# Loading and ordering of the first steps in a gated cross-attention kernel (mLSTM with an int8 feed-forward layer)

## The chip, the cores and the metric

One core of one Trainium2 chip. The metric is the device time of one execution in microseconds (us), the median over several executions; lower is better.

## The reference, cut to what matters

```python
# x, ctx_1024: (32, 256, 256) f32; 8 heads of 32; gains g_xattn, g_ffn: one number each
x = x + tanh(g_xattn) * xattn(layernorm(x), ctx, ctx, igate_kernel, igate_bias, fgate_kernel, fgate_bias, norm_weight)
x = x + tanh(g_ffn) * ffn(layernorm(x), rhs)

def xattn(q, k, v, ...):
    qkv = concatenate([q, k, v]); ig = qkv @ igate_kernel + igate_bias; fg = qkv @ fgate_kernel + fgate_bias
    cs = cumsum(log_sigmoid(fg)); log_D = where(tril, cs[s] - cs[t] + ig[t], -inf)
    D = exp(log_D - max_t(log_D)); C = (q @ k.T / sqrt(32)) * D
    h = (C / (max(abs(sum_t(C)), exp(-max)) + 1e-6)) @ v
    return layernorm over each head's 32 columns (h) * norm_weight

def ffn(lhs, rhs):          # both rounded to int8 with a scale by row of lhs and by column of rhs
    return (q_lhs @ q_rhs) * lhs_scale * rhs_scale
```

## The kernel before, in words

A batch is 256 rows of x and of ctx, two tiles of 128 partitions. The work is a software pipeline over 32 batches, written out by hand: every engine has its own function `step(k)`, a fixed list of calls, each for batch k plus an offset, and runs it for k from -10 to 35 (`run_steps`, L259). An engine works through its list strictly in order; semaphores hold it until its operands are there. So steps -10 to -1 are a prologue in which only the stages with a positive offset do anything, and what stands early in a list can hold up everything behind it. `run_steps` can call setup functions ahead of named steps.

The stages that matter here, in the order of the data:

- SP issues all DMAs (L271 to L385). Ahead of its steps it loads x and the transposed context kT of batches 0 to 3, the identity (`consts[:, 0:P]`), the two gains, the gate kernels and the gate biases (`w_in`, `gate_bias`; L285 to L296), the other constants, the int8 weights and the norm weights. Ahead of step -5 `exponent_constants` (L303) loads `arg_lhs` and `arg_rhs`, twice each for two parities. In step k it loads x of batch k+13 (once the q rows of k+9 have freed the slot), kT of k+9, ctx of k+7, spreads q of k+2 into blocks (`q_blocks`, L335), loads the residual of k, sends the exponent's operands of a pair of batches (`exponent_operands`, L308) and stores the output of k-3.
- ScalarE waits for the gains first (L508), takes their tanh and loads its function table. Then in step k, among others: `q_rows(k+9)` (L558, the layernorm of x), `keep_qT(k+8)` (L513, the transposed q out of PSUM), and, for a quad of four batches at a time, `keep_pre`, `keep_gates`, `gate_exp`, `gate_log`, `keep_cs`, `keep_a` (L579 to L622).
- VectorE: statistics and shifts of the layernorms (`x_stats`, `x_moments`, `both_shifts`), the gates' log-sigmoid (`gate_abs` L840 to `log_forget`), the running maximum of a quad (`scan_m_tile`, `_low`, `_high`, L891 to L906), the products of exponentials and scores (`product`, L823, three groups LOW, HIGH0, HIGH1 per batch), and in `int8_weights` (L746) the rounding of the feed-forward weights, ahead of step -1. `gate_abs(k+4)` stands in its list between `sum_squares(k-1)` and `product(k, LOW)`.
- GpSimd: decayed q and k, values, residuals, and the split of a quad's maxima into three bf16 parts (`split_first` to `split_third`, L437 to L461), which SP then sends as operands.
- TensorE (L1030 to L1279): `columns_q(k+9)` transposes the q rows, `gate_products(k+5)` (L1202) multiplies qT and kT of a quad by the gate weights into the bank `misc[1]`, `gate_rows` turns the result, `cumulative` makes the sums, and per batch `exponent` and `scores` for the three groups, `weighted_values`, `make_state`, `basis_rows`, `z_columns`, `linear`. `misc[1]` is also the bank of `linear`, so `gate_products(b)` waits for `lin_kept` of b-8.

Before the change `gate_products(k+5)` and `gate_rows(k+5)` stand around `basis_rows(k)`, ahead of `exponent(k+1, LOW)`; ScalarE has `keep_pre(k+4)` ahead of `round_rows` and `squares`, and `keep_qT(k+8)` ahead of `q_rows(k+9)`.

## Time and profile before

| what | us |
|---|---|
| median of 3 executions | 421.64 |
| lowest, highest | 419.97, 423.9 |
| the profiled execution | 414.46 |
| its span in the trace | 412.1 |

The profile is of one execution; its span leaves out 2.4 us around it. In the timelines each row has its start and duration in us from the span's start, the engine, the line of the kernel, the operation, out<-in with shapes, and how many instructions are merged (x2); in brackets stands how long the engine had been idle before it, and what released it. Rows with an x of 2 or more run from the first start to the last end.

### The profile page before, as it was taken

To read this page: it belongs to the slowest core of one execution; us is meant where nothing else is said; L and a number is where in the kernel's file an instruction comes from. 1 tells how busy PE (TensorE), PEld (TensorE's weight loads), DVE (VectorE), ACT (ScalarE), POOL (GpSimd) and SP (SyncE) were. 2 spreads that over 40 slices of the span, in tenths; PEclk is the share of its full clock that TensorE was granted. 3 is DMA by queue.
4 is the path that set the end of the run, shared out by engine and by line. 5 is a ranking of instruction groups with operands and counts; after the bars stand their busy time and mean duration, and the time that the engine had idled before them with its cause. 6 is when DMAs were issued, how large, how long until landed. Compare 5 with 4: busy or idle time off the path is not lost.

```text
span 412.1 us, 12191 instructions
## 1 busy us (share of the span) xinstructions
PE 328.7 (80%) x4044; PEld 242.5 (59%) x4044; DVE 306.3 (74%) x886; ACT 280.9 (68%) x723; POOL 245.9 (60%) x264
## 2 busy tenths in 40 slices
PE   0364389898789879888989889888988898999921
PEld 0233257676567667666767667666766665777710
DVE  1423627787799679977799779967888679998972
ACT  1755246796688678867788668767856666878761
POOL 7003222874687647955588467855677568976563
PEclk9999999999999999999799989998989999999965
DMA  5676765441444555455425644444434331433202
GB/s 175 186 205 198 227 216 153 131 135 46 138 134 157 159 159 157 128 164 157 123 65 168 177 136 146 157 134 132 133 93 114 110 103 44 108 101 106 79 26 76
DMA packets 53550, 55.19 MB, mean 134 GB/s; under 512 B 9896, under 2 KB 44940, under 8 KB 53260
## 3 DMA queue, kind: packets, MB, share of 16 engines
q1 hardware_dynamic: 53488, 54.42, 44.3%
q8 instruction: 32, 0.52, 0.6%
q14 instruction: 30, 0.25, 0.2%
HBM read 36.63 MB, written 8.39 MB: 109 GB/s over the span
## 4 chain that ended last, share of the span: by engine, by line
PE 31%; DVE 27%; issue 17%; ACT 8%; DMA 5%; POOL 4%; DVEq 1%; POOLq 0%; ACTq 0%
PE qk_ps L1112 7%; DMA x_in<-x 5%; PE ub_ps L1178 4%; PE misc L1214 4%; DVE z_amax L970 3%; DVE lin L993 3%; PE u_ps L1138 3%; DVE z_scale L976 3%; DVE c_sb L829 3%; PE misc L1162 3%; ACT z L575 3%; DVE f_st L784 2%; DVE h_var L952 2%; DVE ss L943 2%; DVE r_st L811 2%
## 5 line engine op out<-in xcount | busy, mean ns | idle before, releaser
L1112 PE MATMUL qk_ps<-q_blk,kT 128*128 128x256 f32 (+1 forms) x512 | 101.6, 389 | 0.7 <-DVE c_sb L829 0.7
L1112 PEld LDWEIGHTS qk_ps<-q_blk,kT 128*128 128x128 f32 (+1 forms) x512 | 66.9, 168 | 16.6 <-DVE c_sb L829 3.2
L480 POOL TENSOR_TENSOR y<-y,w_head 128x512 f32<-128x512 f32 x32 | 40.9, 1279 | 54.6 <-DVE y L961 54.6
L829 DVE TENSOR_TENSOR c_sb<-d_sb,qk_ps 128x512 f32<-128x512 f32 x96 | 65.1, 679 | 3.9 <-ACT d_sb L549 2.9
L549 ACT ACTIVATE d_sb<-arg_ps 128x512 f32<-128x512 f32 x96 | 56.7, 591 | 5.0 <-PE arg_ps L1092 3.0
L1138 PE MATMUL u_ps<-c_sb,v_row 64*32 64x64 f32 (+1 forms) x2048 | 48.7, 225 | 1.6 <-DVE c_sb L829 1.6
L1073 PE MATMUL misc<-consts,q_row 128*128 128x128 f32 x128 | 24.0, 320 | 30.0 <-ACT q_row L565 20.1
L409 POOL TENSOR_TENSOR q_dec<-q_row,decay_col 128x256 f32<-128x256 f32 x32 | 19.7, 617 | 46.2 <-PE misc L1165 42.8
L1138 PEld LDWEIGHTS u_ps<-c_sb,v_row 64*32 64x32 f32 (+1 forms) x2048 | 34.5, 108 | 14.6 <-DVE c_sb L829 1.8
L488 POOL TENSOR_TENSOR res<-res,y 128x512 f32<-128x512 f32 x32 | 40.8, 1275 | 2.5
L401 POOL TENSOR_TENSOR res<-res,lin 128x512 f32<-128x512 f32 x32 | 40.7, 1271 | 2.2 <-DVE lin L993 2.2
L470 POOL TENSOR_TENSOR v_row<-c_in 128x496 f32<-128x496 f32 x32 | 32.5, 1014 | 14.7 <-DMA c_in<-ctx 14.7
L1178 PE MATMUL ub_ps<-consts,u_sb 128*128 128x132 f32 x256 | 39.5, 301 | 0.7 <-ACT u_sb L525 0.7
L1073 PEld LDWEIGHTS misc<-consts,q_row 128*128 128x128 f32 x128 | 17.9, 165 | 36.0 <-issue 26.0
L575 ACT ACTIVATE z<-res,shift,rstd 128x256 f32<-128x256 f32 x64 | 34.8, 595 | 3.4 <-DVE shift L803 3.4
L1178 PEld LDWEIGHTS ub_ps<-consts,u_sb 128*128 128x128 f32 x256 | 33.5, 201 | 5.6 <-issue 2.6
L431 POOL TENSOR_SCALAR z_q<-z_round 128x512 bf16<-128x512 f32 x32 | 19.9, 621 | 27.3 <-ACT z_round L690 27.2
L565 ACT ACTIVATE q_row<-x_in,shift,rstd 128x256 f32<-128x256 f32 x64 | 34.7, 594 | 0.2 <-DVE shift L803 0.2
L803 DVE SCALAR_TENSOR_TENSOR shift<-mv,rstd 128x4 f32<-128x4 f32 x44 | 19.5, 444 | 17.0 <-ACT rstd L543 16.6
L525 ACT ACTIVATE u_sb<-u_ps 128x512 f32<-128x512 f32 x32 | 19.1, 595 | 18.3 <-PE u_ps L1138 18.2
L690 ACT ACTIVATE z_round<-z,z_inv 128x256 f32<-128x256 f32 x64 | 28.7, 497 | 3.6 <-DVE z_inv L983 3.4
L993 DVE SCALAR_TENSOR_TENSOR lin<-misc,z_scale,gain_row 128x256 f32<-128x256 f32 x64 | 27.7, 475 | 3.3 <-PE misc L1198 3.3
(114 smaller groups left out, 724.8 us busy)
## 6 DMA issues: line engine op xcount, KB each, us to landing
x_in<-x SPq DMA_DIRECT2D x32, 256.0 KB, 3.4
kT<-ctx_T SPq DMA_DIRECT2D x32, 256.0 KB, 3.6
c_in<-ctx SPq DMA_DIRECT2D x32, 256.0 KB, 4.5
q_blk<-qT SPq DMA_DIRECT2D x128, 64.0 KB, 2.9
res<-x SPq DMA_DIRECT2D x32, 256.0 KB, 3.1
out<-res SPq DMA_DIRECT2D x32, 256.0 KB, 2.2
arg_rhs<-c_rhs SPq DMA_DIRECT2D x2, 912.0 KB
arg_rhs<-parts SPq DMA_DIRECT2D x48, 8.0 KB, 2.1
```

The source lines that it names most:

```text
L401: pool.tensor_tensor(rows, rows, lin[:, :, :], ALU.add).then_inc(out_done, 1)
L480: pool.tensor_tensor(y_rows, y_rows, w_head[:, :].unsqueeze(1).to_broadcast([P, T, E]), ALU.mult).then_inc(y_weighted, 1)
L488: pool.tensor_tensor(res[:, b.n % SLOTS], res[:, b.n % SLOTS], y_rows, ALU.add)\
L549: act.activation(d_sb[:, i], arg_ps[:, :, :], ACT.Exp).then_inc(exp_done[i], 1)
L565: rows = act.activation(q_row[:, b.n % LONG, t], x_in[:, b.n % SLOTS, t], ACT.Identity, bias=shift[:, OF_X, t:t + 1], scale=rstd[:, OF_X, ...
L575: rows = act.activation(z[:, t], res[:, b.n % SLOTS, t], ACT.Identity, bias=shift[:, OF_RES, t:t + 1], scale=rstd[:, OF_RES, t:t + 1])
L829: dve.tensor_tensor(c_sb[:, i], d_sb[:, i], qk_ps[(b.n + i) % 2][:, :, :], ALU.mult)\
L993: last = dve.scalar_tensor_tensor(lin[:, t], product_rows[:, t], z_scale[:, b.n % 2, t:t + 1], gain_row[:, :], ALU.mult, ALU.mult)
L1073: last = pe.transpose(misc[0][:, c:c + P], q_row[:, g.n % LONG, t, n * P:(n + 1) * P], ident)
L1112: return pe.matmul(bank[keys, heads], kT[:, b.n % KSLOTS, n, t, keys], q_blk[:, b.n % BLOCKS, :, c:c + HALF], start=True, stop=True)
L1138: last = pe.matmul(u_ps[DH * h:DH * (h + 1), t * HG + n, i0:i0 + HALF], v_row[keys, b.n % SLOTS, t, c:c + DH], c_sb[keys, i, n * HPG + h, ...
L1178: last = pe.matmul(ub_ps[:, t, n * UW:(n + 1) * UW], u_sb[:, i, :], basis[n], start=True, stop=True)
```

## The change

- x, ctx and the output lie in memory by partition (`b p t e`), so that one row of a DMA is 2 KB and not two of 1 KB. Gains, biases and gate kernels are laid out on the host in one block `small` (128 x 99), loaded by the second DMA of all. The norm weights come spread over the partitions, rhs by partition.
- SP loads kT of batches 0 to 3 each one place later; the int8 weights are loaded ahead of step -8, the exponent's constants ahead of step -6, with `arg_rhs` once. VectorE copies it for the other parity (`copy_exponent_constants`, ahead of step -2).
- `int8_weights` of VectorE moves from ahead of step -1 to ahead of step -4, `keep_int8_weights` from 0 to -2; TensorE's `weight_columns` and `int8_weight_rows` to -5 and -4.
- The key half of the first quad's gate products runs ahead of TensorE's step -6 (`first_gate_keys`).
- The three parts of the first quad are made by VectorE (`split_first_quad`), right behind `scan_m_high`; later quads stay with GpSimd, whose `split_third` moves ahead of `values`.
- TensorE's `gate_products(k+5)` moves behind `scores(k+1, LOW)`, keys first, and `gate_rows(k+5)` behind `scores(k+1, HIGH0)`. ScalarE's `keep_pre` moves behind `exponentials(k, LOW)`, `keep_gates` behind `exponentials(k, HIGH0)`, and `q_rows(k+9)` ahead of `keep_qT(k+8)`.
- `exponent_operands` sends each part as it is made, instead of waiting for all three.

```diff
@@ loads
-            load(x_rows, x_in, x_loaded, zero)
+            load(x, x_in, x_loaded, zero)
+            sp.dma_start(small_in[:, :], small).then_inc(small_loaded, 16)
             sp.dma_start(consts[:, 0:P], c_f32[:, 0:P]).then_inc(ident_in, 16)
-            load_keys(zero)
-            sp.dma_start(g_in[:, 0:1], g_xattn.partition_broadcast(P)).then_inc(gains_in, 16)
-            sp.dma_start(g_in[:, 1:2], g_ffn.partition_broadcast(P)).then_inc(gains_in, 16)
             for b in range(1, SLOTS):
-                load(x_rows, x_in, x_loaded, zero + b)
-                load_keys(zero + b)
-            sp.dma_start(w_in[:, :, 0:NH], ig_kernel.rearrange("(c p) h -> p c h", p=P)).then_inc(gate_in, 16)
-            sp.dma_start(w_in[:, :, NH:], fg_kernel.rearrange("(c p) h -> p c h", p=P)).then_inc(gate_in, 16)
-            sp.wait_ge(preset, 1)
-            for m in range(QUAD):
-                for n, bias in ((0, ig_bias), (NH, fg_bias)):
-                    sp.dma_start(gate_bias[32 * m + n:32 * m + n + NH, :], bias.rearrange("(h a) -> h a", a=1))\
-                      .then_inc(gate_in, 16)
+                load(x, x_in, x_loaded, zero + b)
+                load_keys(zero + (b - 1))
+            load_keys(zero + (SLOTS - 1))
             sp.dma_start(consts[:, P:], c_f32[:, P:]).then_inc(consts_in, 16)
...
             def exponent_constants():
+                sp.dma_start(arg_rhs[:, 0], c_rhs.bitcast(BF16)).then_inc(arg_in, 16)
                 for parity in range(2):
                     sp.dma_start(arg_lhs[:, parity], c_lhs.bitcast(BF16)).then_inc(arg_in, 16)
-                    sp.dma_start(arg_rhs[:, parity], c_rhs.bitcast(BF16)).then_inc(arg_in, 16)
...
                 if b.n == 0:
-                    sp.wait_ge(arg_in, 4 * 16)
+                    sp.wait_ge(arg_in, 3 * 16)
+                    sp.wait_ge(arg_copied, 1)
+                wait(sp, arg_made[HIGH1], b + -3)
                 for p in range(PARTS):
                     sp.wait_ge(part_done[p], quad_of(b).count())
-                wait(sp, arg_made[HIGH1], b + -3)
-                for p in range(PARTS):
                     sp.dma_start(arg_rhs[ROW_M + p:ROW_M + p + 1, slot].rearrange("o n g i -> o n (g i)"),
...
-            run_steps(step, before={-5: exponent_constants})
+            run_steps(step, before={-8: int8_weights, -6: exponent_constants})
@@ ScalarE
-            act.wait_ge(gains_in, 2 * 16)
+            act.wait_ge(small_loaded, 16)
...
+                q_rows(k + 9)
                 keep_qT(k + 8)
-                q_rows(k + 9)
                 keep_u(k + -1)
                 keep_cs(k + 3)
                 keep_q_decT(k)
-                keep_pre(k + 4)
                 keep_a(k + 3)
                 round_rows(k + -3)
                 squares(k + -1)
                 exponentials(k, LOW)
-                keep_gates(k + 4)
+                keep_pre(k + 4)
                 norm_floor(k + 1)
                 neg_m127(k + 2)
                 norm_squared(k + -1)
                 exponentials(k, HIGH0)
+                keep_gates(k + 4)
@@ VectorE
+            def copy_exponent_constants():
+                dve.wait_ge(arg_in, 3 * 16)
+                dve.tensor_copy(arg_rhs[:, 1].rearrange("k n g i -> k (n g i)"),
+                                arg_rhs[:, 0].rearrange("k n g i -> k (n g i)")).then_inc(arg_copied, 1)
+
+            def after_first_scan():
+                copy_exponent_constants()
+                keep_int8_weights()
...
+            def split_first_quad(b):
+                if b.n == 0:
+                    dve.wait_ge(m_scanned, 1)
+                    dve.tensor_copy(parts[:, 0], a_m[:, :]).then_inc(part_done[0], 1)
+                    dve.wait_ge(part_done[0], 1)
+                    dve.tensor_tensor(rest[:, :], a_m[:, :], parts[:, 0], ALU.subtract).then_inc(rest_done, 1)
+                    dve.wait_ge(rest_done, 1)
+                    dve.tensor_copy(parts[:, 1], rest[:, :]).then_inc(part_done[1], 1)
+                    dve.wait_ge(part_done[1], 1)
+                    dve.tensor_tensor(parts[:, 2], rest[:, :], parts[:, 1], ALU.subtract).then_inc(part_done[2], 1)
...
                 scan_m_high(k + 3)
+                split_first_quad(k + 3)
                 norm_positive(k + -1)
                 x_moments(k + 10)
...
-            run_steps(step, before={-7: gate_weights, -1: int8_weights, 0: keep_int8_weights})
+            run_steps(step, before={-7: gate_weights, -4: int8_weights, -2: after_first_scan})
@@ TensorE
+            def gate_part(src, slots, b, weights, **ends):
+                for n in range(HG):
+                    for m in range(QUAD):
+                        last = pe.matmul(misc[1][32 * m:32 * (m + 1), 0:S], w_gate[:, weights + n, :],
+                                         src[:, (b.n + m) % slots, n].rearrange("p t i -> p (t i)"),
+                                         start=ends["start"] and n == 0, stop=ends["stop"] and n == HG - 1)
+                return last
+
+            def gate_keys(b):
+                if b.n == 0:
+                    pe.wait_ge(dve_setup, 2)
+                for m in range(QUAD):
+                    wait_dma(pe, k_loaded, b + m)
+                wait_last(pe, (lin_kept, b + -8), (a_kept, quad_of(b) + -1))
+                gate_part(kT, KSLOTS, b, HG, start=True, stop=False)
...
             def gate_products(b):
 
                 if starts_quad(b):
-                    if b.n == 0:
-                        pe.wait_ge(dve_setup, 2)
+                    if b.n > 0:
+                        gate_keys(b)
                     wait(pe, qT_kept, b + 3)
...
+                    gate_part(qT, LONG, b, 0, start=False, stop=True).then_inc(pre_made, 1)
...
-                gate_products(k + 5)
                 basis_rows(k)
-                gate_rows(k + 5)
                 exponent(k + 1, LOW)
                 scores(k + 1, LOW)
+                gate_products(k + 5)
                 exponent(k + 1, HIGH0)
                 scores(k + 1, HIGH0)
+                gate_rows(k + 5)
                 z_columns(k + -2)
                 decay_columns(k + 3)
                 exponent(k + 1, HIGH1)
 
-            run_steps(step, before={-2: weight_columns, -1: int8_weight_rows, 0: weights_kept})
+            run_steps(step, before={-6: first_gate_keys, -5: weight_columns, -4: int8_weight_rows, 0: weights_kept})
```

## Rows read from the trace of the kernel before

**Rows 1.** The page's part 4, shares of the chain by engine, whole span

```profile
PE 31%; DVE 27%; issue 17%; ACT 8%; DMA 5%; POOL 4%; DVEq 1%; POOLq 0%; ACTq 0%
```

**Rows 2.** Busy time by stretch: PE, PEld, DVE, ACT, POOL, PEclk, DMA share, GB/s

```profile
0.00:59.00 59.00, 24.68 (x138) 15.89 (x138) 19.71 (x84) 25.98 (x65) 17.20 (x20) 1.00 0.68 200
59.00:376.00 317.00, 284.55 (x3673) 213.40 (x3673) 262.43 (x736) 234.78 (x609) 210.37 (x227) 0.97 0.44 130
```

**Rows 3.** Chain of waits, 0 to 64 us: start, us, what

```profile
24.50 18.95 DMA x_in<-x
...
46.01 0.75 DVE w_head L750
...
54.64 3.40 PE misc L1214 x32
```

**Rows 4.** Timeline of ACT, 0 to 64 us: start, us, instruction, idle before

```profile
9.92 0.20 ACT L509 ACTIVATE g_tanh<-g_in 128x2 f32<-128x2 f32 x1 [7.91 <-DMA g_in<-g_ffn]
...
12.20 1.09 ACT L565 ACTIVATE q_row<-x_in,shift,rstd 128x256 f32<-128x256 f32 x2 [0.23 <-DVE shift L803]
...
14.56 0.60 ACT L518 ACTIVATE qT<-misc 128x512 f32<-128x512 f32 x1 [0.77 <-PE misc L1073]
...
26.17 1.08 ACT L565 ACTIVATE q_row<-x_in,shift,rstd 128x256 f32<-128x256 f32 x2
...
38.38 1.08 ACT L565 ACTIVATE q_row<-x_in,shift,rstd 128x256 f32<-128x256 f32 x2
...
47.26 1.08 ACT L565 ACTIVATE q_row<-x_in,shift,rstd 128x256 f32<-128x256 f32 x2
```

**Rows 5.** DMA issues and us to landing, windows 1.2:1.7 and 50.2:50.3

```profile
consts<-c_f SPq DMA_DIRECT2D x1, 64.0 KB, 2.6
...
arg_lhs<-parts SPq DMA_DIRECT2D x1, 24.0 KB, 3.2
```

**Rows 6.** Timeline of POOL, 0 to 64 us, first and last of the parts

```profile
37.38 0.61 POOL L441 TENSOR_SCALAR parts<-a_m 32x512 bf16<-32x512 f32 x1 [13.79 <-DVE a_m L889]
...
40.86 1.15 POOL L460 TENSOR_TENSOR parts<-rest,parts 32x512 bf16<-32x512 f32 x1
```

**Rows 7.** Timeline of DVE, 0 to 64 us

```profile
31.39 0.23 DVE L844 SCALAR_TENSOR_TENSOR f_abs<-gates 128x64 f32<-128x64 f32 x1 [5.25 <-ACT gates L593]
...
48.02 0.28 DVE L765 TENSOR_SCALAR rhs_spread<-consts,rhs_gain 128x128 f32<-128x128 f32 x1
...
49.32 0.43 DVE L770 TENSOR_SCALAR rhs_qT<-rhs_round 128x512 bf16<-128x512 f32 x1
...
60.56 0.69 DVE L829 TENSOR_TENSOR c_sb<-d_sb,qk_ps 128x512 f32<-128x512 f32 x1
```

**Rows 8.** The page's part 6, and SP's queue, timeline of 0 to 64 us

```profile
arg_rhs<-c_rhs SPq DMA_DIRECT2D x2, 912.0 KB
...
44.46 2.50 SPq L344 DMA_DIRECT2D q_blk<-qT  x4
...
50.27 0.59 SPq L327 DMA_DIRECT2D arg_lhs<-parts  x1
```

**Rows 9.** Chain of waits, 200 to 262 us, one quad's start

```profile
228.56 1.93 PE misc L1214 x32
230.49 1.10 PE ub_ps L1178 x8
231.59 0.39 PE misc L1226 x4
...
232.31 0.87 PE qk_ps L1112 x8
```

**Rows 10.** Timelines of PE and of DVE, 223 to 236 us

```profile
228.56 1.07 PE L1214 MATMUL misc<-qT,w_gate 128*32 128x256 f32 x16 [1.47 <-DVE lin L993]
...
232.33 0.17 DVE L929 TENSOR_TENSOR n_pos<-ub_ps,n_floor 128x16 f32<-128x16 f32 x1 [2.55 <-ACT sq L662]
...
233.50 0.67 DVE L829 TENSOR_TENSOR c_sb<-d_sb,qk_ps 128x512 f32<-128x512 f32 x1
```

More of the change, by code:

```diff
@@ L44, with flamingo_program @@
 GAIN_UNIT = 8.0
-def flamingo_program(nc, x, ctx, ctx_T, g_xattn, g_ffn, ig_kernel, ig_bias, fg_kernel, fg_bias, norm_weight, rhs,
-                     c_f32, c_bf16, c_lhs, c_rhs, out):
-    x_rows = x.rearrange("b (t p) e -> p b t e", p=P)
-    ctx_rows = ctx.rearrange("b (t p) e -> p b t e", p=P)
-    out_rows = out.rearrange("b (t p) e -> p b t e", p=P)
+SMALL = 3 + 6 * 2 * NH
+def flamingo_program(nc, x, ctx, ctx_T, small, norm_weight, rhs, c_f32, c_bf16, c_lhs, c_rhs, out):
     stack = ExitStack()
@@ L266, in dram, with slot_of @@
         def dram(rows, at):
-            return rows[:, at.n]
+            return rows[at.n].rearrange("p t e -> p (t e)")
+        def slot_of(tile, slot):
+            return tile[:, slot].rearrange("p t e -> p (t e)")
         block = stack.enter_context(nc.Block())
@@ L354, in load_ctx @@
                     wait(sp, v_made, b + -CSLOTS)
-                    load(ctx_rows, c_in, c_loaded, b)
+                    load(ctx, c_in, c_loaded, b)
             def load_kT(b):
@@ L365, in load_x @@
                     wait(sp, q_rows_done, b + -SLOTS)
-                    load(x_rows, x_in, x_loaded, b)
+                    load(x, x_in, x_loaded, b)
             def load_residual(b):
@@ L371, in load_residual @@
                     wait_dma(sp, stored, b + -SLOTS)
[L372 removed]
+                    load(x, res, res_loaded, b)
             def step(k):
@@ L437, in split_first @@
             def split_first(b):
-                if starts_quad(b):
+                if starts_quad(b) and b.n > 0:
                     pool.wait_ge(m_scanned, quad_of(b).count())
@@ L444, in split_rest @@
             def split_rest(b):
-                if starts_quad(b):
+                if starts_quad(b) and b.n > 0:
                     wait(pool, part_done[2], quad_of(b) + -1)
@@ L1316, in host_constants, with small_inputs @@
     return {"c_f32": c_f32, "c_bf16": bf16_bits(eye), "c_lhs": bf16_bits(lhs), "c_rhs": bf16_bits(rhs)}
-_INS = ['x', 'ctx_1024', 'g_xattn', 'g_ffn', 'L0_xattn_igate_kernel', 'L0_xattn_igate_bias',
-        'L0_xattn_fgate_kernel', 'L0_xattn_fgate_bias', 'L0_xattn_outnorm_weight', 'L0_ffn_rhs']
-_CONSTANTS = ['c_f32', 'c_bf16', 'c_lhs', 'c_rhs']
+def small_inputs(inputs):
+    small = np.zeros((P, SMALL), np.float32)
+    small[:, 0] = np.asarray(inputs["g_xattn"])[0]
+    small[:, 1] = np.asarray(inputs["g_ffn"])[0]
+    weights = small[:, 3:].reshape(P, 6, 2 * NH)
+    for n, gate in ((0, "igate"), (NH, "fgate")):
+        for m in range(QUAD):
+            small[32 * m + n:32 * m + n + NH, 2] = np.asarray(inputs[f"L0_xattn_{gate}_bias"])
+        weights[:, :, n:n + NH] = np.asarray(inputs[f"L0_xattn_{gate}_kernel"]).reshape(6, P, NH).transpose(1, 0, 2)
+    return small
 def kernel(**inputs):
```

80 lines of the change are left out of this document (38 added, 42 removed).

## The prediction

> **What bounds the kernel now.** I read the shares of the chain first, then busy time by stretch, then the chain and the timelines of the first 64 us, and last one quad of the middle. The chain of the whole span belongs to no single engine: TensorE 31%, VectorE 27%, and 17% that the profile calls issue [rows 1]. By stretch the kernel has three parts [rows 2]. From 0 to 59 us TensorE works 24.68 of 59 us, though the DMA engines are 68% busy: a prologue, in which everything waits for something. From 59 to 376 us TensorE works 284.55 of 317 us (90%) and VectorE 262.43 (83%): 32 steps of some 10 us. The last 36 us are a tail that the change leaves as it is. So time can be taken from the prologue, and in the middle only from the few bubbles.
>
> The prologue's chain [rows 3] is one long wait, the load of `x_in` issued at 24.50 that lands 18.95 us later, then `int8_weights` on VectorE from 46.01 on, and last the gate products of the second quad, 3.40 us directly ahead of the first exponent. Three more things stand in the timelines: ScalarE idles until 9.92 for the two gains, and the first `q_row` comes at 12.20 [rows 4]; the rounds of q rows take 2.79 us each (12.20 to 26.17, five rounds); and GpSimd needs from 37.38 to 42.01 for the three parts [rows 6].
>
> **The change part by part.** I write q(n) for the start of batch n's q rows on ScalarE; all times are in the profiled execution.
>
> *Small inputs as one block.* Twelve small DMAs (gains, gate kernels, biases) become one. The tanh now waits for the second DMA issued, at about 1.24 us. The nearest row in that place is the 64 KB of the identity, which landed 2.6 us after its issue there [rows 5]; so the tanh runs at 3.9 and not at 9.92. The rest of the way to q(0) is unchanged (2.28 us): q(0) at 6.2, 6.0 earlier. Bounds: nothing (if the block needed as long as the gains) to 6.2. Rows by partition halve the number of descriptors of every x, ctx and out transfer; in the middle no engine waits for one of them, so I cost that at nothing there, in the tail at most the 0.1 us by which a store could land earlier.
>
> *q_rows ahead of keep_qT.* ScalarE waits 0.77 us per round for TensorE's transposes [rows 4]. With the q rows first that wait falls, but the chain log, exponent, shift through VectorE becomes bare; I take 0.4 of the 0.77. Five rounds give 2.0: q(5) at 26.17 - 6.0 - 2.0 = 18.2. Bounds 0 to 3.9.
>
> *Key half early.* The 16 key products of the first quad run before step -6, while TensorE waits for q rows. Half of 3.40, so 1.7, leaves the path [rows 3]: the gates are 9.7 earlier now.
>
> *int8 weights early.* On VectorE the block takes 46.01 to 49.75, 3.7 us [rows 3, 7]. It now stands before step -4, from about 18.1 to 21.85, followed by the statistics of batch 6 (1.0). `gate_abs` of the first quad is queued behind both. It was at 31.39 [rows 7], would be at 21.7, and comes at 22.8: +1.1, so 8.6 earlier. In exchange the block no longer stands ahead of the first exponent.
>
> *First parts by VectorE.* They stand between the scan and `x_moments` of batch 7, so all of it is on VectorE's path to q(7). Nearest rows: 0.43 for a rounding of 128x512 to bf16, 0.69 for a two-input product of 128x512 [rows 7]; two of each are 2.2. Bounds: four times the 0.28 of the shortest row, 1.1, to GpSimd's own 4.6 [rows 6]. q(7) is 38.38 - 8.6 + 2.2 = 32.0, 6.4 earlier.
>
> *Constants once.* `arg_rhs` is 912 KB per copy [rows 8]; one of two goes, and VectorE copies 4096 bf16 per partition before step -2. The trace has no such copy. From 128 to 512 elements a single-input operation grows from 0.28 to 0.43 [rows 7], 0.39 ns per element: 0.28 + 3968 x 0.39 ns = 1.8 us, which I take. Bounds: 0.43 (the longer row itself) and 8 x 0.69 = 5.5. The wait for x of batch 8, which landed at 43.45, is gone, as its load no longer has 1.8 MB of constants directly ahead of it. q(8) is then 32.0 + 1.8 (copy) + 0.8 (two copies of the int8 weights, by the 0.43) + 1.0 (statistics) + 1.0 (log, exponent, shift; both estimates) = 36.6, against 47.26: 10.6 earlier.
>
> That load also holds up whoever is queued behind it: x_in landed after 18.95 us where 64 KB took 2.6 [rows 3, 5], although the DMA engines were only 68% busy [rows 2]. The change now issues it ahead of x of batch 7, which is the fourth rival below. The Trainium skill (DMA: Bandwidth & Descriptors, "Why a DMA increments its semaphore by 16 and not by 1") says that a copy is spread over the largest number up to 16 that divides its slowest dimension: 114 rows would use 6 engines, 19 rows each, and the others could not help. By that rule one load instead of two halves the hold-up and does not remove it, which speaks against this edit; no row shows the engines one by one.
>
> *To the first exponent.* Two ways lead there. TensorE: after q(8) come keep_qT of 7, the transposes of 8, q(9), keep_qT of 8 (now behind q(9), where it adds 1.1) and `make_state` of batch 0, some 6.2 us (q rows twice 1.1, keep_qT twice 0.6 [rows 4]; estimates: 1.1 from log to shift, 1.7 for `make_state`): 42.8. SP: after q(7) (end 33.1) three loads are issued (1.4 us), then the four q blocks and six operand DMAs; from the first of these to the last issue 5.8 us passed (44.46 to 50.27), and the last landed 3.2 later [rows 5, 8]: 33.1 + 1.4 + 5.8 + 3.2 = 43.5. SP is the later one, so 0.7 us of the copy's uncertainty is covered.
>
> *Gate products behind the first exponent.* In the first quad they come back behind it: VectorE's first product waits at `gate_abs` until the gates are there. 43.5 + 0.33 exponent + 0.87 scores + 3.40 gate products + 1.20 (second exponent and scores) + 0.39 gate rows + 0.7 (my estimate for ScalarE's copy and `gate_abs`) = 50.4, against 60.56 [rows 3, 7, 9]: 10.2 earlier, which I round to 10. That is the gain of the prologue.
>
> In the six later quads TensorE stands 1.47 us before the gate products, for `lin` of VectorE [rows 10], 8.8 in all. This wait falls. But what is late next? `gate_abs` stands in VectorE's queue ahead of the first product, and the gates now come only after the products, the second scores and the gate rows. TensorE is free at 228.56 - 1.47 = 227.1. With 0.5 for keep_qT behind the q rows, then 1.10 basis, 0.33, 0.87 scores, 1.93 products, 1.20 second exponent and scores, 0.39 rows and 0.7 on ScalarE and `gate_abs` [rows 9] the first product starts at 234.1, where it started at 233.50. VectorE's wait of 2.55 at `n_pos` only moves to `gate_abs`. What it does behind (h_var, second product) is then ready at once, so the 0.6 is mostly made good by the end of the step. I take 0 for these quads; bounds -1.47 and +0.6 each, and more in the third rival.
>
> **The sum.** 414.46 (span 412.1 and 2.4 around it) - 10.0 = 404.5. The median of the runs shown is 421.64, 7.2 above the profiled execution; since the gain is a piece of prologue and no percentage, I subtract it there too: 411.6.
>
> **The rivals.** (1) The gates' order costs: 0.6 per quad is not made good, six times 3.6 us: 415.2. For it speaks the working above; against it that VectorE has waits later in the quad. (2) The order pays: the 1.47 comes back six times, 8.8: 402.8. For it speaks TensorE's 90%; against it the gates' chain just worked out. (3) The other side: the new wait of VectorE at `gate_abs`, from its sum of squares (232.33 - 2.55 and some 0.9 of small work, so 230.7) to 234.0, 3.3 us, is no replacement of the old one but comes on top in each quad, because VectorE's queue with 83% cannot catch up. Six times 3.3 are 20, less 10: 431.6. It decides from 1.7 us per quad on. Against it: the old wait of 2.55 at `n_pos` in the same place must vanish at the same time. (4) The change does not do what it says for DMA: x of batch 7, issued at about 14.5 (end of q(3)) right behind the remaining constants, lands as late after its issue as x of batch 8 did, at 33.4, and not at about 25.5 (3 and half of the other 16 us). VectorE wants it at 24.4, but waits for the cumulative sums until 26 anyhow; at 33.4 all behind is 9 later and 1 of gain is left: 420.6. For it speaks the 18.95; against it the halved constants.
>
> **How the numbers follow.** Forecast 0.58, rival 1 0.17, rival 2 0.12, rival 4 0.08, rival 3 0.05. The likeliest gives 411.6. Its unknowns (q rounds, parts, copy, block) give about 3 us either way; the range 403 to 418 takes in rivals 1 and 2 and leaves out 3 and 4. A difference of about 1%, 4 us, can be told from none. Forecast, rivals 1 and 2 are faster by over 1%: 0.86 (a part of their tails lost to the middle); within 1% 0.09, slower 0.05.
>
> **What would show it.** In the profile after: the tanh at about 4 us and q(0) at 6; rounds of 2.4; the four part operations on VectorE in 2.2 us, the copy in 1.8; no wait of VectorE for `x_in` near batch 8; first exponent at 43 to 44, released by the operand DMAs; first `c_sb` product near 50.4; in the middle no TensorE wait for `lin` before the gate products, but a VectorE wait at `gate_abs` of about 3 us, and a quad as long as before (44 to 46 us). A quad longer or shorter by over 1 us, or a first product outside 48 to 54, would make the prediction wrong.

## The result and the profile after

The changed kernel takes 400.93 us (median of 4 runs, 397.5 to 403.01), the kernel before in the same comparison 420.81 (4 runs, 417.15 to 423.9): ratio 0.9547, 95% interval 0.944 to 0.9655. That is 20 us less. Ratios and intervals, here and below, compare the fast runs of both kernels alone (an execution over 1.5% above the fastest of its kernel counts as slow), while medians are of all runs. I had forecast 10 us less and a range that began at 403, 2 us above what was measured. The profiled execution took 397.5 us, against 414.46 before.

The shares of the chain and the busy time by stretch of the kernel after (columns as in [rows 1, 2]; the stretches are cut at the first exponent, and the tail of 35.5 us is left out):

```profile
span 394.5 us, 12154 instructions
...
PE 35%; DVE 23%; issue 16%; ACT 13%; DMA 5%; POOL 4%; SPq 2%; DVEq 1%; ACTq 0%; POOLq 0%
...
0.00:44.00 44.00, 16.62 (x102) 11.06 (x102) 22.60 (x89) 25.65 (x64) 12.55 (x14) 0.79 0.68 212
44.00:359.00 315.00, 289.21 (x3704) 213.75 (x3704) 255.26 (x735) 233.37 (x609) 210.50 (x229) 0.97 0.46 136
```

Against [rows 2] the prologue is 15 us shorter, but the middle stretch now also holds the gate products of the second quad (batches 4 to 7), which stood ahead of the first exponent before. VectorE is busy 255 us in it instead of 262, though it has nearly the same work there. That is the first sign of something I had not counted.

The chain of waits after, 0 to 56 us, beside [rows 3]: the load of x still leads it, now that of batch 7 with 12.77 us where it was that of batch 8 with 18.95, and `int8_weights` is no longer in it.

```profile
13.80 12.77 DMA x_in<-x
...
46.63 3.22 PE misc L1216 x32
```

ScalarE's and VectorE's timelines after, beside [rows 4, 7]:

```profile
3.76 0.20 ACT L501 ACTIVATE g_tanh<-small_in 128x2 f32<-128x2 f32 x1 [1.75 <-DMA small_in<-small]
...
6.04 1.09 ACT L557 ACTIVATE q_row<-x_in,shift,rstd 128x256 f32<-128x256 f32 x2 [0.23 <-DVE shift L802]
...
36.69 1.09 ACT L557 ACTIVATE q_row<-x_in,shift,rstd 128x256 f32<-128x256 f32 x2
```

```profile
21.34 0.19 DVE L843 SCALAR_TENSOR_TENSOR f_abs<-gates 128x64 f32<-128x64 f32 x1
...
26.60 0.75 DVE L783 BATCH_NORM_STATS2 f_st<-x_in 128x6 f32<-128x256 f32 x2 [3.42 <-DMA x_in<-x]
...
29.78 0.41 DVE L910 CAST parts<-a_m 32x512 bf16<-32x512 f32 x1
...
31.40 0.68 DVE L916 TENSOR_TENSOR parts<-rest,parts 32x512 bf16<-32x512 f32 x1
...
32.91 1.22 DVE L771 COPY arg_rhs<-arg_rhs 114x4096 bf16<-114x4096 bf16 x1
...
51.78 0.23 DVE L843 SCALAR_TENSOR_TENSOR f_abs<-gates 128x64 f32<-128x64 f32 x1 [7.95 <-ACT gates L583]
51.92 1.28 DVE L828 TENSOR_TENSOR c_sb<-d_sb,qk_ps 128x512 f32<-128x512 f32 x2
```

And TensorE, where the first exponent waits for the last operand DMA, as in the SP way of the forecast:

```profile
44.29 0.64 PE L1098 MATMUL arg_ps<-arg_rhs,arg_lhs 114*64 114x512 bf16 x1 [1.49 <-DMA arg_lhs<-parts]
```

**Where the time went.** The start of `exponent(i, LOW)` marks batch i on TensorE. It is read from the timeline of PE (L1087 before, L1098 after):

| batch | before | after | earlier by |
|---|---|---|---|
| 0 | 59.17 | 44.29 | 14.9 |
| 1 | 67.62 | 58.76 | 8.9 |
| 5 | 108.49 | 99.38 | 9.1 |
| 10 | 162.46 | 153.41 | 9.1 |
| 18 | 252.78 | 239.59 | 13.2 |
| 31 | 383.85 | 367.10 | 16.8 |

At batches 1, 5 and 10 the lead stands at 9 (inside a quad it swings by some 4 us, since the gates' order moved the long steps); 10 were forecast for the prologue. From there it grows by another 8. That growth is not steady: in a second traced execution of the same kernel (`after_again`, below) the lead is 9.3 at batch 1 and only 11.7 at batch 31. What is steady is one step: the third of every quad (2 to 3, 6 to 7, and so on) is shorter, 10.67 before and 9.45 after for batches 6 to 7, 10.68 and 9.43 for 10 to 11, 10.68 and 9.48 for 14 to 15. In this step GpSimd splits the maxima of a quad.

### The profile page after: what moved, and what is told of

Read it like the earlier page. It is cut to its first block, busy times and chain, and to the rows that moved or that the text cites. A ratio compares the mean times of both kernels' runs of the same rounds, so it can differ in the third digit from the quotient of the medians.

```text
span 394.5 us, 12154 instructions
## 1 busy us (share of the span) xinstructions
PE 326.0 (83%) x4044; PEld 238.3 (60%) x4044; DVE 301.0 (76%) x891; ACT 279.3 (71%) x723; POOL 241.6 (61%) x259
## 4 chain that ended last, share of the span: by engine, by line
PE 35%; DVE 23%; issue 16%; ACT 13%; DMA 5%; POOL 4%; SPq 2%; DVEq 1%; ACTq 0%; POOLq 0%
PE qk_ps L1123 9%; DMA x_in<-x 4%; PE misc L1216 4%; PE u_ps L1149 4%; PE ub_ps L1189 3%; PE misc L1173 3%; DVE z_scale L986 3%; DVE z_amax L980 2%; DVE lin L1003 2%; PE arg_ps L1103 2%; ACT q_row L557 2%; ACT z L567 2%; DVE r_st L810 2%; DVE c_sb L828 2%; DVE f_st L783 2%
## 5 line engine op out<-in xcount | busy, mean ns | idle before, releaser
L1123 PE MATMUL qk_ps<-q_blk,kT 128*128 128x256 f32 (+1 forms) x512 | 103.0, 393 | 2.1 <-DVE c_sb L828 2.1
L1189 PEld LDWEIGHTS ub_ps<-consts,u_sb 128*128 128x128 f32 x256 | 34.5, 207 | 2.4 <-ACT u_sb L517 0.9
L1084 PE MATMUL misc<-consts,q_row 128*128 128x128 f32 x128 | 22.3, 303 | 12.0 <-ACT q_row L557 7.3
L1103 PE MATMUL arg_ps<-arg_rhs,arg_lhs 114*128 114x512 bf16 x64 | 24.8, 388 | 6.4 <-ACT d_sb L541 4.9
L783 DVE BATCH_NORM_STATS2 f_st<-x_in 128x6 f32<-128x256 f32 x64 | 24.0, 416 | 6.5 <-DMA x_in<-x 6.4
L517 ACT ACTIVATE u_sb<-u_ps 128x512 f32<-128x512 f32 x32 | 19.1, 596 | 13.4 <-PE u_ps L1149 13.2
L1084 PEld LDWEIGHTS misc<-consts,q_row 128*128 128x128 f32 x128 | 17.2, 156 | 16.8 <-issue 9.3
```

The costliest lines, as they stand in the source:

```text
L1084: last = pe.transpose(misc[0][:, c:c + P], q_row[:, g.n % LONG, t, n * P:(n + 1) * P], ident)
L1123: return pe.matmul(bank[keys, heads], kT[:, b.n % KSLOTS, n, t, keys], q_blk[:, b.n % BLOCKS, :, c:c + HALF], start=True, stop=True)
L1189: last = pe.matmul(ub_ps[:, t, n * UW:(n + 1) * UW], u_sb[:, i, :], basis[n], start=True, stop=True)
```

## The mechanism that was missed

The timelines of GpSimd and VectorE before, in the step from batch 14 to 15:

```profile
211.36 0.61 POOL L454 TENSOR_SCALAR parts<-rest 32x512 bf16<-32x512 f32 x1
211.94 1.01 POOL L470 TENSOR_TENSOR v_row<-c_in 128x496 f32<-128x496 f32 x1
212.91 1.15 POOL L460 TENSOR_TENSOR parts<-rest,parts 32x512 bf16<-32x512 f32 x1
...
212.00 2.08 DVE L803 SCALAR_TENSOR_TENSOR shift<-mv,rstd 128x4 f32<-128x4 f32 x1
214.25 1.09 DVE L921 TENSOR_SCALAR m_col<-m_sum 128x64 f32<-128x64 f32 x1
```

`shift` works on 128x4 elements and takes 0.16 us in the median of its 44 rows. Here it takes 2.08: it starts 0.06 behind the start of `v_row` on GpSimd and ends at 214.08, 0.02 behind the end of GpSimd's third part (212.91 + 1.15). Behind it `m_col` waits for the next GpSimd operation in the same way (1.09 us). GpSimd runs `v_row` and the third part without a gap. After the change:

```profile
199.77 0.61 POOL L446 TENSOR_SCALAR parts<-rest 32x512 bf16<-32x512 f32 x1
200.47 1.15 POOL L452 TENSOR_TENSOR parts<-rest,parts 32x512 bf16<-32x512 f32 x1
201.58 1.00 POOL L462 TENSOR_TENSOR v_row<-c_in 128x496 f32<-128x496 f32 x1
...
200.42 0.16 DVE L802 SCALAR_TENSOR_TENSOR shift<-mv,rstd 128x4 f32<-128x4 f32 x1
...
200.99 0.68 DVE L931 TENSOR_SCALAR m_col<-m_sum 128x64 f32<-128x64 f32 x1
```

The third part now follows the second and leaves a gap of 0.09 us (200.38 to 200.47). `shift` starts in it, at 200.42, and takes 0.16. Over the whole kernel, groups by line, VectorE's `shift`, before and after:

```profile
L803 DVE SCALAR_TENSOR_TENSOR shift<-mv,rstd 128x4 f32<-128x4 f32 x44 | 19.5, 444 | 17.0 <-ACT rstd L543 16.6 <-issue 0.3
```

```profile
L802 DVE SCALAR_TENSOR_TENSOR shift<-mv,rstd 128x4 f32<-128x4 f32 x44 | 8.7, 198 | 8.8 <-ACT rstd L535 8.8
```

The shut-out shows as busy time of VectorE, not as a wait; so no view of waits named it. The Trainium skill (SBUF — State Buffer, "SBUF: two separate sides") states that VectorE and GpSimd share a pair of ports as an exclusive lock, and that whichever instruction starts first gets the pair for its whole length; an operation of VectorE with two SBUF inputs counts, or one in a two-port mode, against a GpSimd operation that reads SBUF. `shift` has two such inputs, `mv` and `rstd`. The rows agree with this, 2.08 us beside GpSimd against 0.16, though no view shows the ports or the mode of an operation. They show more: here VectorE did not get in between two GpSimd instructions that follow each other without a gap.

## The experiments

All kernels but the first are the kernel before or after with one edit, or with a few where the text says so; none leaves a part of the computation out. Each stands against the kernel before on the same chip, whose medians were 419.33 us (the first four kernels), 418.98 (`add_third`, `undo_third`, `prologue_only`, `spread`) and 419.13 (the other four), of 17 runs each. The kernel after was run again in the first of these comparisons alone; a difference to it from another comparison is marked as such.

**The kernel after again**, unchanged.

> The changed kernel once more, as the mark for the other runs of this call: 0.950 to 0.957 of the kernel before, some 19 us less. If its half-clock stretches in the middle vary from run to run, the profiled span varies by a few us with them.

400.57 us (397.78 to 405.83, 6 runs), ratio 0.9603, interval 0.9533 to 0.9673; 0.950 to 0.957 was expected. By this ratio the gain is 16.6 us, by the medians 18.8; the first comparison gave 19 and 20. So it lies between 16 and 20 us, and the forecast of 10 is outside of both intervals.

**The order of the gate products.** `undo_order` takes it back in the kernel after; `add_order` makes it alone in the kernel before. Both move ScalarE's `keep_pre` and `keep_gates` with it.

```diff
-                exponent(k + 1, LOW)
-                scores(k + 1, LOW)
                 gate_products(k + 5)
+                basis_rows(k)
+                gate_rows(k + 5)
+                exponent(k + 1, LOW)
+                scores(k + 1, LOW)
                 exponent(k + 1, HIGH0)
                 scores(k + 1, HIGH0)
-                gate_rows(k + 5)
```

> The changed kernel with the gate products and gate rows back ahead of the first exponent on TensorE, and keep_pre and keep_gates back in their old places on ScalarE. Theory A (the order of the gates is worth the wait for lin, rival 2 of the prediction): 8 to 10 us slower than the changed kernel, ratio to before about 0.975, and TensorE waits 1.5 us for lin in six quads again. Theory B (the order is worth nothing in the middle, as forecast, and the extra gain is elsewhere): within 2 us of the changed kernel, ratio 0.950 to 0.958.

> The kernel before with only the new places of the gate products, gate rows, keep_pre and keep_gates. Theory A (order pays in the middle): 8 to 10 us less than the kernel before, ratio about 0.978, wait for lin gone, first exponent 4 us earlier. Theory B (order worth nothing): ratio 0.995 to 1.005. Rival 3 of the prediction (the wait at gate_abs comes on top): ratio above 1.01.

`undo_order` 400.32 us, ratio 0.9576 (0.9494 to 0.9657), against 400.57 for the kernel after on the same chip. `add_order` 415.88, ratio 0.9976 (0.9928 to 1.0024). Neither differs from no effect, as the prediction had it. The waits of the kernel after show how the exchange goes (engine, operation, releaser: total us, times, longest):

```profile
DVE f_abs L843 <- ACT gates L583: 24.4, 7, 7.9
```

```profile
PE misc L1258 <- DVE lin L1003: 8.8, 6, 1.5
```

TensorE's wait for `lin` ahead of the gate products is gone (7.8 us in all before), and the one ahead of the cumulative sums stays as it was (8.8 us, 9.5 before); VectorE waits 24.4 us for the gates, 7.9 for those of the second quad (the first one's are there in time) and 2.4 to 3.2 in each of the other six. The two steps that the order touches exchange their lengths: from batch 7 to 9 it takes 12.83 + 11.64 = 24.5 us before and 9.97 + 14.97 = 24.9 after. A part of that second step ran at half clock (last section); the same two steps from batch 15 on, at full clock, take 9.83 + 14.02 = 23.9.

**The layout of x, ctx and out.** `undo_layout` takes back the rows by partition.

```diff
+    x, ctx, out = (a.rearrange("b (t p) e -> b p t e", p=P) for a in (x, ctx, out))
-            return rows[at.n].rearrange("p t e -> p (t e)")
+            return rows[at.n]
```

> The changed kernel with x, ctx and out in their old layout, two rows of 1 KB per partition in every transfer. Theory A (DMAs do not bound the middle): 0 to 2 us slower than the changed kernel, all of it in the first 44 us. Theory C (the extra gain comes from fewer descriptors throughout): 5 to 10 us slower, ratio about 0.97, spread evenly over the batches.

398.32 us, ratio 0.9576 (0.9511 to 0.9642). The layout is worth nothing that can be told, and the interval leaves out the 0.97 that was expected if the extra gain came from it.

**GpSimd's order.** `add_third` makes this one edit in the kernel before, `undo_third` takes it back in the kernel after. `prologue_only` takes back the order of the gates, that of GpSimd and that of the q rows in the kernel after, so that the edits of the prologue are left.

```diff
-                values(k + 4)
                 split_third(k + 3)
+                values(k + 4)
```

> The kernel before with one edit alone: on GpSimd split_third runs ahead of values in every quad. Theory D (in one step of each quad the two GpSimd operations back to back hold up VectorE's small shift for 2.1 us, and the new order opens a gap through which it slips): step 3 of every quad 9.45 us and not 10.7, VectorE's shift rows 9 us in all and not 19.5, 7 to 9 us less in all, ratio 0.979 to 0.985. Theory E (the edit only sends operands earlier, which nobody waits for): ratio 0.997 to 1.003.

> The changed kernel with values ahead of split_third on GpSimd as before. Theory D: 7 to 9 us slower than the changed kernel, ratio to before about 0.978, shift rows back at 19 us. Theory E: ratio 0.957 as the changed kernel.

> The changed kernel with all edits of the middle undone: gate order, GpSimd's order, and keep_qT ahead of q_rows again. What is left is the prologue (and the layout). If prologue and GpSimd's order add up: about 9 us less than before, ratio 0.977 to 0.982, second exponent (batch 1) near 59. If the prologue is worth more than its 9 us in the trace: ratio under 0.97.

`add_third` 412.26 us against 418.98, ratio 0.986 (0.980 to 0.992; 12 runs): 6.7 us less by the medians, 5.8 by the ratio, and the interval leaves out no effect. `undo_third` 408.93, ratio 0.9866 (0.9771 to 0.9962): 8.4 more than the 400.57 of the kernel after in the first comparison. `prologue_only` 409.93, ratio 0.9822 (0.9631 to 1.0014): 9.05 less than before by the medians and 7.4 by the ratio, whose wide interval just takes in no effect. In its trace the first exponent comes at 47.62 and batch 1 at 56.07, 11.6 us earlier than before, since nothing new stands between them. The group of `shift` in `add_third` and in `undo_third`:

```profile
L803 DVE SCALAR_TENSOR_TENSOR shift<-mv,rstd 128x4 f32<-128x4 f32 x44 | 9.6, 218 | 14.8 <-ACT rstd L543 14.4 <-issue 0.3
```

```profile
L802 DVE SCALAR_TENSOR_TENSOR shift<-mv,rstd 128x4 f32<-128x4 f32 x44 | 20.4, 463 | 8.9 <-ACT rstd L535 8.9
```

It goes with this edit alone and in both directions. The step from batch 6 to 7 is 9.41 in `add_third`, 10.79 in `undo_third`. Not all of this stays: the step behind it, 7 to 8, is 13.38 in `add_third` where it was 12.83, so that 0.7 of the 1.26 us are left in this quad. One step of `add_third` did not get shorter, and it shows the cause once more, within one execution. From batch 10 to 11 `shift` came 0.13 us behind the start of the third part instead of ahead of it, was held up to its end, and then `m_col` came behind the start of `v_row`:

```profile
169.10 1.15 POOL L460 TENSOR_TENSOR parts<-rest,parts 32x512 bf16<-32x512 f32 x1
...
169.23 1.04 DVE L803 SCALAR_TENSOR_TENSOR shift<-mv,rstd 128x4 f32<-128x4 f32 x1
170.44 2.07 DVE L921 TENSOR_SCALAR m_col<-m_sum 128x64 f32<-128x64 f32 x1
```

The two took 3.11 us, and the step 10.61, as before the edit; where they took 0.82 (batch 14 to 15) it was 9.42.

A rival reading is that the edit pays because the third part, and the operand DMA behind it, comes about 1 us earlier. The waits speak against it: neither in the kernel before nor in `add_third` does TensorE wait for an operand DMA at any exponent.

By the ratios, the prologue's 7.4 and GpSimd's 5.8 us add up to 13 of the 16.6 to 19 us; by the medians, 9.05 and 6.7 to 8.4 add up to 16 or 17 of 19 or 20. The 3 to 6 us that are left are within what the intervals allow, and no run places them.

**The gap by another order.** If the gap alone paid, it would do so too with `values` ahead of the whole split. `values_first`, in the kernel before:

```diff
+                values(k + 4)
                 split_first(k + 3)
                 split_rest(k + 3)
                 split_second(k + 3)
-                values(k + 4)
                 split_third(k + 3)
```

> The kernel before with one edit: values runs ahead of split_first on GpSimd, so the three parts are ready no earlier than before, but between split_second and split_third GpSimd has to wait for its own result. Theory D (the gap between two GpSimd operations lets VectorE's shift through): as add_third, shift rows 9 to 11 us in all and not 19.5, step 3 of every quad near 9.45 us, ratio 0.980 to 0.988. Theory H (what pays is that the parts, and the operand DMAs behind them, come 1 us earlier): nothing gained, ratio 0.997 to 1.003, shift rows 19 us.

414.48 us, ratio 0.9965 (0.9912 to 1.0019): no effect that can be told, where I had expected 0.980 to 0.988. Its timelines of GpSimd and VectorE, batch 14 to 15, and the groups of `m_col` and `shift`:

```profile
214.87 1.15 POOL L460 TENSOR_TENSOR parts<-rest,parts 32x512 bf16<-32x512 f32 x1
215.99 1.27 POOL L401 TENSOR_TENSOR res<-res,lin 128x512 f32<-128x512 f32 x1
...
213.13 1.00 DVE L952 SCALAR_TENSOR_TENSOR h_var<-n_sq,ss 128x16 f32<-128x16 f32 x1
214.65 0.15 DVE L803 SCALAR_TENSOR_TENSOR shift<-mv,rstd 128x4 f32<-128x4 f32 x1
214.96 2.35 DVE L921 TENSOR_SCALAR m_col<-m_sum 128x64 f32<-128x64 f32 x1
```

```profile
L921 DVE TENSOR_SCALAR m_col<-m_sum 128x64 f32<-128x64 f32 x8 | 12.1, 1517 | 0.3
L803 DVE SCALAR_TENSOR_TENSOR shift<-mv,rstd 128x4 f32<-128x4 f32 x44 | 8.6, 196 | 14.1 <-ACT rstd L543 13.8 <-issue 0.3
```

The rows of `shift` fell as in `add_third`, but the hold-up only moved. `m_col` waits out the third part and `res` behind it (215.99 + 1.27 = 217.26; it ends at 217.31), and `h_var` takes 1.00 instead of 0.17. Added up over this step, `shift`, `m_col` and `h_var` take 3.50 us (0.15 + 2.35 + 1.00), against 3.34 before (2.08 + 1.09 + 0.17) and 1.01 after (0.16 + 0.68 + 0.17). The step stayed at 10.62, as did those from 6, 10 and 18. In the other three quads the three operations took less, and the third step was short: from batch 22 to 23 `h_var`, `shift` and `m_col` took 0.21, 0.52 and 0.56 us, and the step 9.12, as in `add_third`. So it is the sum on VectorE that sets this step, and not the duration of `shift`. Three short steps of seven gained less in all than the runs can tell from nothing.

**The front.** `undo_front` brings gains, gate kernels and biases in twelve small transfers again, and kT of a batch ahead of the next x.

```diff
-            sp.dma_start(small_in[:, :], small).then_inc(small_loaded, 16)
...
+            for n in range(2):
+                sp.dma_start(small_in[:, n:n + 1], small[:, n:n + 1], allow_slow_non_contiguous=True).then_inc(gains_in, 16)
...
+                    sp.dma_start(gate_bias[rows, :], small[rows, 2:3], allow_slow_non_contiguous=True).then_inc(small_loaded, 16)
```

> The changed kernel with gains, gate kernels and biases loaded again in twelve small DMAs behind the preloads. As the prediction priced it: tanh near 9.9, first q rows near 12.2 and not 6.0, 6 us more if nothing else waits; since x of batch 7 then no longer waits 3.4 us for its load, 3 to 6 us slower than the changed kernel, ratio 0.965 to 0.975.

402.81 us (4 runs), ratio 0.9692 (0.9505 to 0.9879). The tanh came at 5.36, where I had expected 9.9 and the kernel after has 3.76; so twelve transfers and their later place in the queue explain 1.6 of the 6.2 us that separate the kernels before and after. The rest stays open: this kernel loads two columns of `small`, not one number spread over 128 partitions as the kernel before does, and that form was not tried. The first exponent came at 47.98 instead of 44.29, by as much as x of batch 7 landed later (30.34 instead of 26.58). The 2.2 us between the medians, of two comparisons, are less than the interval; the prologue's 3.7 are read from one trace of each.

**The constants over more DMA engines.** The load of 114 rows is cut in 112 and 2 (`spread`, in the kernel after).

```diff
-                sp.dma_start(arg_rhs[:, 0], c_rhs.bitcast(BF16)).then_inc(arg_in, 16)
-                for parity in range(2):
-                    sp.dma_start(arg_lhs[:, parity], c_lhs.bitcast(BF16)).then_inc(arg_in, 16)
+                for rows in (slice(0, 112), slice(112, KARG)):
+                    sp.dma_start(arg_rhs[rows, 0], c_rhs.bitcast(BF16)[rows]).then_inc(arg_in, 16)
+                    for parity in range(2):
+                        sp.dma_start(arg_lhs[rows, parity], c_lhs.bitcast(BF16)[rows]).then_inc(arg_in, 16)
```

> The changed kernel with the exponent's constants loaded as rows 0 to 111 and rows 112 to 113, not as 114 rows. Theory F (114 rows use few DMA engines, and x of batch 7 waits in the queues of these): x of batch 7 lands within 6 us of its issue and not after 12.8, VectorE's wait of 3.4 us for it goes, all behind is 3 us earlier: first exponent near 41.3, ratio about 0.950. Theory G (it waits for the bytes, whoever moves them): landing within 1 us of the 12.8, first exponent at 44.3, ratio 0.957.

397.25 us (394.59 to 399.98), ratio 0.9597 (0.9483 to 0.9712). Two timelines of `spread`, VectorE's statistics of batch 7 and the first exponent:

```profile
23.27 0.74 DVE L784 BATCH_NORM_STATS2 f_st<-x_in 128x6 f32<-128x256 f32 x2
```

```profile
41.43 0.64 PE L1099 MATMUL arg_ps<-arg_rhs,arg_lhs 114*64 114x512 bf16 x1 [1.30 <-DMA arg_lhs<-parts]
```

Busy time from 12 to 28 us, first the kernel after, then `spread` (the last two columns are DMA share and GB/s):

```profile
12.00:28.00 16.00, 9.00 (x73) 5.87 (x74) 8.45 (x34) 9.16 (x26) 1.69 (x2) 0.92 0.92 275
```

```profile
12.00:28.00 16.00, 10.91 (x76) 7.22 (x75) 10.62 (x39) 9.35 (x25) 2.03 (x2) 0.88 0.97 316
```

x of batch 7 landed 6.1 us after its issue instead of 12.8, VectorE works on it 3.3 us earlier (23.27 against 26.60), and the first exponent comes 2.9 earlier. That fits the rule of the Trainium skill that the prediction drew on (DMA: Bandwidth & Descriptors, "Why a DMA increments its semaphore by 16 and not by 1"): 112 rows divide by 16, and of the numbers up to 16 the largest that divides 114 is 6. The engines one by one are in no view. In the whole time it does not show: the ratio 0.9597 is that of the kernel after, 0.9603, where I had expected 0.950, and the medians of the two comparisons, 397.25 and 400.57, differ by less than the intervals.

**The best version**, `best`: `spread`, and SP sends the first batch's q blocks and operands ahead of step -2 instead of behind that step's loads.

```diff
-            run_steps(step, before={-8: int8_weights, -6: exponent_constants})
+            def first_operands():
+                q_blocks(At(0, B), first=True)
+                exponent_operands(At(0, B), first=True)
+
+            run_steps(step, before={-8: int8_weights, -6: exponent_constants, -2: first_operands})
```

> The run spread, and the first q blocks and exponent operands issued by SP ahead of the loads of step -2. They are ready long before, so the operands should land 1.4 us earlier, where TensorE's own way to make_state becomes the later one: first exponent at 40 to 40.5 (41.4 in spread), 1 us less in all, ratio 0.945 to 0.955.

396.55 us (394.61 to 398.4), ratio 0.9577 (0.9501 to 0.9653), first exponent at 40.25. It has the lowest median of the study; against `spread` the difference is within the spread of the runs, against the kernel after (400.57 in another comparison) it is some 4 us. By the ratios, 0.9577 and 0.9603, `best` and the kernel after are not told apart; 0.945 to 0.955 was expected.

**The other shut-outs.** VectorE's `z_scale` works on 128x2 elements and takes 755 ns on average after the change, 169 ns at least. `best_wait` adds to `best` that GpSimd's `y` waits until VectorE has done `z_inv` of the batch before.

```diff
                     pool.wait_ge(y_done, b.count())
+                    wait(pool, z_inv_done, b + -1)
```

> The run best, and GpSimd's weigh_heads waits in addition until VectorE has computed z_inv of the batch before. In the changed kernel VectorE's z_scale takes 0.17 us at least but 0.75 on average, 24.1 us in 32, always beside GpSimd's y product. Theory D (GpSimd's long operations shut VectorE's small ones out): z_scale rows fall to 6 us in all, VectorE's chain in the middle is 0.5 us shorter per batch, 8 to 17 us less than best, ratio 0.91 to 0.935. If GpSimd's later products of y become the bound instead (its residual late for VectorE's r_stats): no gain or a loss, and waits of r_stats for GpSimd appear.

408.61 us, ratio 0.9882 (0.9795 to 0.9968), 12 more than `best`. The group of `z_scale` in `best` and in `best_wait`, then the waits of `best_wait`:

```profile
L991 DVE TENSOR_SCALAR z_scale<-z_amax 128x2 f32<-128x2 f32 x32 | 25.2, 788 | 1.1
```

```profile
L992 DVE TENSOR_SCALAR z_scale<-z_amax 128x2 f32<-128x2 f32 x32 | 6.2, 193 | 1.1
```

```profile
DVE r_st L816 <- POOL res L486: 25.4, 25, 2.0
```

```profile
POOL y L478 <- DVE z_inv L999: 105.9, 31, 5.4
```

The mechanism holds here too: 19 us of apparent VectorE work were GpSimd's. But the wait gives back more than that: GpSimd is late with `res`, for which VectorE waits 25.4 us, the second of the two outcomes that were expected. The shut-out is cheaper than this way around it. The edit in the changed kernel adds no such wait.

## Why the prediction was wrong

**The failed step is a missing term.** The change section lists that `split_third` moves ahead of `values` on GpSimd in all quads. My sum priced the parts of the first quad on VectorE and did not price this move at all; for the middle I took only the gates' order, at 0. The runs put it at 5.8 to 6.7 (`add_third`, by ratio and by medians) or 8.4 us (`undo_third`). In the traces the third step of the seven quads is some 1.2 us shorter, and the step behind it takes back about half of that in most of them. The row that would have shown it was there: `shift` on average 444 ns, for 128x4 elements, while its median is 160. None of my steps looked for groups whose mean is far above their usual row. I read the middle by its waits, and a shut-out is no wait. With this term the forecast for the profiled execution is 404.5 less 5.8 to 8.4, so 396 to 399, and 397.5 was measured; for the median it is 411.6 less the same, 403 to 406, where 400.93 was measured. The rest is in the last step of the sum, below.

**The prologue held**, step by step, in the profiled execution:

| step | forecast | measured |
|---|---|---|
| tanh; q(0) | 3.9; 6.2 | 3.76; 6.04 |
| a round of q rows | 2.4 | 2.23 |
| q(5) | 18.2 | 17.26 |
| `int8_weights` | 3.7 | 3.24 (17.15 to 20.39) |
| `gate_abs` of the first quad | 22.8 | 21.34 |
| x of batch 7 landed | 25.5 | 26.6 |
| the four parts on VectorE | 2.2 | 2.30 |
| q(7) | 32.0 | 33.03 |
| copy of `arg_rhs` | 1.8 | 1.22 |
| q(8) | 36.6 | 36.69 |
| first exponent | 43.5 | 44.29 |
| first `c_sb` | 50.4 | 51.92 |

In the table errors of both signs cancel, which was luck. The rounds saved 0.56 each and not 0.4; that lead was lost at x of batch 7, where rival 4's mechanism came at part size: VectorE waited 3.42 us, because the load right behind the constants landed 12.8 us after its issue and not after 11. The copy was cheaper by 0.6. To the first exponent SP was the later way, as forecast. Behind it the forecast was 0.7 short: from the first exponent to the first `c_sb` 6.9 us were forecast and 7.6 came, since exponent and scores ran at half clock and took 2.34 us (44.29 to 46.63) where I had 1.20 from rows at full clock. So the first `c_sb` came 8.6 us earlier and batch 1 8.9 us, where I took 10 (rounded from 10.2): the prologue is worth 1 us less than forecast.

**The gates' order** was rightly put at 0. The wait at `gate_abs` came with 2.4 to 3.2 us per quad (about 3 were forecast), and VectorE's old wait at `n_pos` is gone from the view of waits. The interval of `add_order` runs from 3.0 us less to 1.0 more, so rivals 1 (3.6 more), 2 (8.8 less) and 3 (20 more) are all out, and 400.32 without the order against 400.57 with it agrees. The measured time comes nearest to rival 2's 402.8, but not by its mechanism. That time also lay just outside the range of 403 to 418, which was said to take it in. TensorE's wait for `lin` ahead of the gate products vanished as forecast, and paid nothing that can be told. One of the signs named in advance did show: a quad took 42.9 us before and 41.7 after (batches 1 to 29), 1.1 less, where over 1 was to make the prediction wrong; in `after_again` it was 42.5.

**From the profiled execution to the median** I added 7.2 us, the difference between 421.64, a median of three runs, and 414.46. For the kernel after it was 3.4 (400.93 - 397.5). So of the 10.7 us by which the forecast of 411.6 was too high, 7.0 are in the profiled execution, where 404.5 was forecast, and 3.7 in this step. The 421.64 was high: with more runs the kernel before had medians of 418.98 to 420.81. The size of the missing term fits the 7.0 so well in part by luck, as single executions of the kernel after lie between 397.5 and 405.8. `prologue_only`, 7 to 9 us under the kernel before, is what the forecast described.

## What to carry to other kernels

List, by line and shape, every group of small operations and compare its mean with its shortest row; where a 128x4 operation takes 2 us, look at what GpSimd runs at that moment, and count that as a term before anything is said of waits. Changing the order of two GpSimd instructions can pay or not, depending on which VectorE operation meets them: add up the durations of all the small operations of that step, not of one. Before a trace's distance to the median is carried over as a term, take more than three runs: here it was 7.2 us before and 3.4 after. And whenever an edit appears in the list of changes, it gets a line in the sum, were it a zero with its reason.

## What the runs showed of the hardware

**In these rows the hold-up mostly has the length of GpSimd's run of instructions without a gap.** `shift` took 2.08 us beside 1.01 + 1.15 us of GpSimd, `m_col` 2.35 beside 1.15 + 1.27. `m_col` has one tensor input and is held up like `shift`, which has two. A gap of 0.09 us was enough to let `shift` in. After the change `m_col` got in between the third part and `v_row`, which have no gap (0.68 us, to 201.67); in `values_first` it did not between the third part and `res`. Why there and not here stays open.

**TensorE falls to half clock in the middle of the kernel**, though it is busy for some 90% of it. Busy time by stretch, before and after (the granted clock is the third value from the end):

```profile
194.10:201.00 6.90, 6.80 (x32) 5.61 (x32) 3.12 (x14) 3.05 (x8) 3.43 (x5) 0.51 0.24 61
```

```profile
25.10:48.90 23.80, 10.52 (x58) 6.35 (x62) 10.36 (x33) 8.72 (x23) 5.35 (x7) 0.51 0.50 158
96.70:100.10 3.40, 3.40 (x20) 2.79 (x20) 2.19 (x6) 2.25 (x7) 2.30 (x4) 0.57 0.06 11
```

A granted clock of 0.50 is the level of 1.2 GHz, half of the other one, 2.4 GHz. The stretches in the middle are of 3.4 or 6.8 us. In the kernel after there are four, from 97.2, 141.5, 185.9 and 271.2 on. Each begins 0.9 to 1.7 us behind the end of a wait of 1.51 us of TensorE for `lin`, ahead of the cumulative sums:

```profile
95.70 0.38 PE L1258 MATMUL misc<-lf,consts 128*128 128x32 f32 x2 [1.51 <-DVE lin L1003]
```

The same wait at 227.45, and a shorter one of 1.22 at 312.93, brought no fall. So it may be that such a wait costs more than its length, and not the same in each execution; no run tested it. Counted in windows of 1 us between the exponents of batches 1 and 31, the kernel after spent 13.6 us at half clock in the execution shown and 308.3 us in all; the same kernel again spent 20.5 and 313.9. So 6.9 us more at half clock went with 5.5 more in time, which is most of what two spans of this kernel differ by (394.5 and 400.6). A difference of less than that between two single traces says nothing; it needs medians, or steps outside such stretches.

**The prologue, too, runs at half clock for the most part, before the change as after it.** The value of 1.00 in [rows 2] does not show this, for the trace before has no record of the clock ahead of 57.6; the durations do. Sixteen of the gate products take 1.93 us in its prologue, where they take 1.07 in the middle [rows 10], and 1.94 after the change in the stretch from 25.1 to 48.9:

```profile
25.57 1.93 PE L1214 MATMUL misc<-qT,w_gate 128*32 128x256 f32 x16
```

```profile
46.56 1.94 PE L1216 MATMUL misc<-kT,w_gate 128*32 128x256 f32 x16
```

What differs is where the clock rises: at 57.6 before, in the gate products ahead of the first exponent, and after the change about 49, in the gate products behind it. So the first exponent takes 0.64 us and not 0.40, and 1.1 us more go into it and its scores. What engine activity sets the clock was not tried.
